# Sums of squares on ScalarE, logits read from PSUM, dummy products at the start, and a refitted order

**Profile.** One profiled execution on the slowest core, in us unless ns is written; L12 is line 12 of the kernel. 1 busy time (PEld: TensorE's weight loads), 2 busy tenths in 40 slices (PEclk: granted clock), 3 DMA queues, 4 the chain that ended last, 5 costly groups with the idle time before them and its releaser, 6 DMA issues.

```text
span 964.1 us, 21181 instructions
## 1 busy us (share of the span) xinstructions
PE 914.5 (95%) x8704; PEld 728.0 (76%) x8704; DVE 686.6 (71%) x1992; ACT 425.3 (44%) x872; POOL 285.6 (30%) x564
## 2 busy tenths in 40 slices
PE   5989999999999999999999999999999999999996
PEld 3657875799766897589966688569996679857996
DVE  5886878665588688866468778876647867786742
ACT  1437445433244745433234583543224466444331
POOL 4112253102611225321442124511152212631015
PEclk9999999999999999999999999999999999999998
DMA  6500000000000000000000000000000000000000
GB/s 198 210 7 2 1 6 5 2 1 1 10 9 6 2 1 7 3 2 2 4 10 12 1 2 4 6 2 2 1 6 7 1 1 2 1 2 2 1 1 12
DMA packets 7856, 13.38 MB, mean 14 GB/s; under 512 B 2288, under 2 KB 6512, under 8 KB 7280
## 3 DMA queue, kind: packets, MB, share of 16 engines
q1 hardware_dynamic: 7760, 12.04, 3.7%
HBM read 10.99 MB, written 1.05 MB: 12 GB/s over the span
## 4 chain that ended last, share of the span: by engine, by line
PE 80%; DVE 7%; ACT 7%; POOL 3%; issue 2%; DMA 1%; SPq 0%; POOLq 0%; DVEq 0%; ACTq 0%
PE banks L841 12%; PE banks L824 10%; PE banks L1016 6%; PE banks L964 5%; PE banks L850 5%; PE banks L1054 5%; PE banks L916 4%; PE banks L885 4%; PE banks L1006 3%; PE banks L994 3%; ACT big L385 3%; PE banks L980 2%; PE banks L987 2%; PE banks L831 2%; DVE top L580 2%; DVE big L581 2%
## 5 line engine op out<-in xcount | busy, mean ns | idle before, releaser
L580 DVE TENSOR_REDUCE top<-banks 128x8 f32<-128x960 f32 (+1 forms) x128 | 151.9, 1186 | 55.9 <-PE banks L1006 25.9
L314 POOL TENSOR_TENSOR rstd<-mean_var,powers 128x1 f32<-128x1 f32 x128 | 24.8, 194 | 519.4 <-DVE mean_var L555 519.4
L385 ACT ACTIVATE big<-banks 120x1024 f32<-120x1024 f32 (+1 forms) x128 | 129.7, 1025 | 107.2 <-PE banks L841 107.1
L581 DVE TENSOR_TENSOR big<-banks,top 128x960 f32<-128x960 f32 (+1 forms) x128 | 152.5, 1191 | 4.4
L841 PE MATMUL banks<-const,big 128*120 128x128 f32 (+1 forms) x1024 | 136.0, 278 | 2.6 <-DVE big L581 2.3
L841 PEld LDWEIGHTS banks<-const,big 128*120 128x120 f32 (+1 forms) x1024 | 113.6, 141 | 22.5 <-issue 11.6
L824 PE MATMUL banks<-extra,q_heads 32*128 32x512 f32 (+1 forms) x384 | 108.4, 641 | 3.7 <-ACT extra L390 2.0
L315 POOL TENSOR_TENSOR rstd<-rstd,powers 128x1 f32<-128x1 f32 x128 | 72.9, 570 | 10.0
L365 ACT ACTIVATE xT<-banks 128x128 f32<-128x128 f32 x80 | 22.2, 278 | 115.7 <-PE banks L785 114.8
L916 PEld LDWEIGHTS banks<-xT,weights 128*128 128x128 f32 x512 | 67.3, 192 | 2.1
L850 PE MATMUL banks<-big,v_ones 128*32 128x128 f32 (+1 forms) x1536 | 59.0, 278 | 10.2 <-ACT big L385 9.9
(11 more groups left out here) (193 smaller groups left out, 1701.5 us busy)
## 6 DMA issues: line engine op xcount, KB each, us to landing
weights<-weights_dram SPq DMA_DIRECT2D x1, 2048.0 KB, 16.4
weights<-weights_dram SPq DMA_DIRECT2D x1, 1801.0 KB, 11.2
weights<-weights_dram SPq DMA_DIRECT2D x1, 1410.0 KB, 19.4
x_in<-x_dram SPq DMA_DIRECT2D x16, 64.0 KB, 1.7
const<-c_dram SPq DMA_DIRECT2D x2, 512.0 KB, 9.4
out_dram<-xl SPq DMA_DIRECT2D x16, 64.0 KB, 1.5
const<-c_dram SPq DMA_DIRECT2D x1, 770.0 KB, 6.5
raw_rows<-rows_dram SPq DMA_DIRECT2D x3, 256.2 KB, 6.0
```

What stands on the lines that cost most here:

```text
L385: act.activation(probs[s][0:keys, :], banks[s][0:keys, :], ACT.Exp, scale=scale)\
L580: link(dve.tensor_reduce(largest, sc, AX.X, ALU.max))
L581: dve.tensor_tensor(shifted[s][:, 0:8 * keys].rearrange("p (i j t) -> p i j t", i=2, j=4), sc, largest.unsqueeze(3).to_broadcast([128, 2, ...
```

**Starting point.**

| | before |
|---|---|
| device time, median of 3 runs (lowest to highest) | 966.99 us (966.94 to 969.68) |
| the profiled execution: its time, its span | 965.93 us, 964.1 us |
| TensorE matmul busy | 914.5 us (95%) |
| TensorE weight load busy (beside the matmuls) | 728.0 us (76%) |
| VectorE busy | 686.6 us (71%) |
| ScalarE busy | 425.3 us (44%) |
| GpSimd busy | 285.6 us (30%) |
| chain that ended last: TensorE, VectorE, ScalarE, GpSimd | 80%, 7%, 7%, 3% |
| granted TensorE clock, mean | 0.995 |

**Reference program.**

```python
# layer 0: 16 experts, the best two of each row, then a shared expert
scores = softmax(xt @ gate_w.T)
top_w, top_i = top_k(scores, 2)
def _time(space): return sqrt(clip(sum(space * space, -1) + 1.0, 1e-6))
def _llinear(x, W, b):
    s = x @ W.T + b
    return concatenate([_time(s), s], -1)
def _lmlp(x, W1, b1, W3, b3, W2, b2):
    s = silu(_llinear(x, W1, b1)[..., 1:]) * _llinear(x, W3, b3)[..., 1:]
    return _llinear(concatenate([_time(s), s], -1), W2, b2)
def _lresnet(x, y, w):
    z = x + w * y
    inner = -z[..., :1] ** 2 + sum(z[..., 1:] ** 2, -1)
    return z / sqrt(clip(-inner, 1e-6))
# y starts at the origin; y = _lresnet(y, expert, weight) for both experts, then the shared one

# layer 1: 4 experts, the best one of each row
expert_idx = argmax(x @ W_router, -1)
h = gelu(einsum('th,ehi->tei', x, W1) + b1)
y = einsum('te,tei->ti', one_hot(expert_idx, 4), h) @ Wo + bo + x      # then a layer norm
```

**Modification.**

`zeros` is a new bf16 tile of 128 x 512, cleared by GpSimd as its first instruction; TensorE then multiplies it 14 times into the second bank of slot 3 before its first real step. The copies of the router logits from PSUM to `lg` by ScalarE (`e.gate`, `f.route`) are gone: VectorE and the exponential read the logits in PSUM, the negated maximum is one instruction, and the last comparison in `choose` writes the three parts of the mask itself. The three sums of squares of `e.out` go from VectorE to ScalarE as a new step `e.squares` (`Square` with `accum_out`). The order strings of all four engines are new; they are left out here.

```diff
--- before.py
+++ after.py
@@ -65,12 +65,12 @@
              "xn7", "out_ready"],
     "act": ["xT0", *attention(0, "q", "v", "probs", "oraw", "probs", "oraw", "oT"),
             "v1", "xT1", *attention(1, "q", "probs", "oraw", "probs", "oraw", "oT"), "mlp_act",
-            "xT2", "logits", "gexp", "shared_silu", "silu", "silu", "maskT", "square", "sumsT", "outsT", "time_part", "lks", "lvs",
+            "xT2", "gexp", "shared_silu", "silu", "silu", "maskT", "square", "sumsT", "outsT", "time_part", "otime_in", "lks", "lvs",
             "xT4", "gate_exp", *attention(2, "q", "v", "probs", "oraw", "probs", "oraw", "oT"),
-            "xT5", "lqs", "probs3", "probs3", "oT3", "xT6", "flg", "fmT", "fact"],
+            "xT5", "lqs", "probs3", "probs3", "oT3", "xT6", "fmT", "fact"],
     "dve": ["var0", *attention(0, "kx", "shifted", "shifted", "onorm"), "x_taken",
             "var1", *attention(1, "kx", "shifted", "shifted", "onorm"),
-            "var2", "top", "masks", "shared", "hidden", "hidden", "kept", "kept", "time_in", "otime_in",
+            "var2", "top", "masks", "shared", "hidden", "hidden", "kept", "kept", "time_in", "oes",
             "inner", "inner", "inner", "var3", "var4", "kx2", "key_gate", *attention(2, "shifted", "shifted", "onorm"),
             "var5", *attention(3, "shifted", "onorm", "shifted", "onorm"), "var6", "fchosen", "fT", "var7"],
     "pe": ["xflip0", "qkv0", *attention(0, *2 * ("scores", "flipped", "mixed"), "oflip", "oflip", "y"),
...
@@ -172,6 +172,7 @@
         cleared = stack.enter_context(nc.semaphore("cleared"))
         vv_clear = stack.enter_context(nc.semaphore("vv_clear"))
         lv_clear = stack.enter_context(nc.semaphore("lv_clear"))
+        warm = stack.enter_context(nc.semaphore("warm"))
         parts_step = stack.enter_context(nc.semaphore("parts_step"))
         parts_ready = stack.enter_context(nc.semaphore("parts_ready"))
 
@@ -181,6 +182,7 @@
         raw = sb("raw_rows", [128, nrows])
         part = sb("row_parts", [128, nrows], BF16)
         powers = sb("powers", [128, 8])
+        zeros = sb("zeros", [128, 512], BF16)
 
         def w(i, name, rows_=128):
             return W[i][0:rows_, wcol[i][0][name]]
@@ -209,7 +211,6 @@
         top = per_slot("top", [128, H])
         rsum = per_slot("rsum", [128, H])
         gate = per_slot("gate", [128, 2])
-        lg = per_slot("lg", [128, NE])
         pr = per_slot("pr", [128, NE])
         sm = per_slot("small", [128, 32])
         best = per_slot("best", [128, 8])
@@ -283,6 +284,7 @@
 
         @block.gpsimd
         def _(pool):
+            pool.memset(zeros[:, :], 0.0).then_inc(warm, 1)
             for j, value in enumerate([-0.5, 0.5, 1e-5, 1e-6, 1e-12, 1.0, 1.0, 1.0]):
                 pool.memset(powers[:, j:j + 1], value).then_inc(cleared, 1)
             for s in range(SLOTS):
@@ -408,13 +410,9 @@
                                              bias=w(1, "bm1")[:, c:c + 1])
                     ins.then_inc(ev["mlp_act"][s], 1)
 
-                def router():
-                    act.wait_ge(ev["gate"][s], nth(n, "gate"))
-                    act.activation(lg[s][:, :], b[s][1][:, 128:128 + NE], ACT.Copy).then_inc(ev["logits"][s], 1)
-
                 def router_exp():
                     act.wait_ge(ev["top"][s], nth(n, "top"))
-                    act.activation(pr[s][:, :], lg[s][:, :], ACT.Exp, bias=sm[s][:, 19:20],
+                    act.activation(pr[s][:, :], b[s][1][:, 128:128 + NE], ACT.Exp, bias=sm[s][:, 19:20],
                                    accum_out=sm[s][:, 20:21]).then_inc(ev["gexp"][s], 1)
 
                 def shared_silu():
@@ -450,6 +448,13 @@
                                              scale=sm[s][:, 3 + j:4 + j])
                     ins.then_inc(ev["time_part"][s], 1)
 
+                def output_squares():
+                    act.wait_ge(ev["oes"][s], nth(n, "oes"))
+                    for j in range(3):
+                        ins = act.activation(squares[s][:, D * j:D * j + D], oe[s][:, D * j:D * j + D], ACT.Square,
+                                             accum_out=sm[s][:, 6 + j:7 + j])
+                    ins.then_inc(ev["otime_in"][s], 1)
+
                 def wide_k_out():
                     act.wait_ge(ev["lkv"][s], nth(n, "lkv", 0))
                     act.activation(wk[s].rearrange("p (i c) -> p i c", i=2),
@@ -470,10 +475,6 @@
                     act.wait_ge(ev["oflip3"][s], nth(n, "oflip3"))
                     act.activation(woT[s], banks[s][:, :], ACT.Copy).then_inc(ev["oT3"][s], 1)
 
-                def expert_logits():
-                    act.wait_ge(ev["flogits"][s], nth(n, "flogits"))
-                    act.activation(lg[s][:, 0:NF], b[s][1][:, 128:128 + NF], ACT.Copy).then_inc(ev["flg"][s], 1)
-
                 def masked_out():
                     act.wait_ge(ev["fflip"][s], nth(n, "fflip"))
                     act.activation(mT[s][:, :], b[s][1][:, 256:320].bitcast(BF16), ACT.Copy).then_inc(ev["fmT"][s], 1)
@@ -487,15 +488,15 @@
                     **attend(0, T, HD ** -0.5),
                     "a1.v": lambda: v_out(1, C, "kv1"), "x1.xT": lambda: flip_out(1), "a1.q": lambda: q_out(1),
                     **attend(1, C, HD ** -0.5), "a1.mlp": mlp_relu,
-                    "x2.xT": lambda: flip_out(2), "e.gate": router, "e.exp": router_exp, "e.shared": shared_silu,
+                    "x2.xT": lambda: flip_out(2), "e.exp": router_exp, "e.shared": shared_silu,
                     "e.silu0": lambda: silus(0), "e.silu1": lambda: silus(1), "e.flip": masks_out, "e.square": square_all, "e.sums": sums_out, "e.oT": outputs_out,
-                    "e.time": time_part, "l.k": wide_k_out, "l.v": wide_v_out,
+                    "e.time": time_part, "e.squares": output_squares, "l.k": wide_k_out, "l.v": wide_v_out,
                     "x4.xT": lambda: flip_out(4), "a2.q": lambda: q_out(2), "a2.v": lambda: v_out(2, T, "qkv2"),
                     **attend(2, T, HD ** -0.5 / 0.1),
                     "x5.xT": lambda: flip_out(5), "l.q": wide_q_out,
                     "l.exp0": lambda: exps(3, C, LHD ** -0.5, 0), "l.exp1": lambda: exps(3, C, LHD ** -0.5, 1),
                     "l.oT": wide_o_out,
-                    "x6.xT": lambda: flip_out(6), "f.route": expert_logits, "f.mT": masked_out, "f.gelu": gelu,
+                    "x6.xT": lambda: flip_out(6), "f.mT": masked_out, "f.gelu": gelu,
                 }
 
             walk("act", steps, arrivals)
@@ -606,9 +607,9 @@
                     dve.memset(pad[s][:, :], 0.0).then_inc(ev["x_taken"][s], 1)
 
                 def top_logit():
-                    dve.wait_ge(ev["logits"][s], nth(n, "logits"))
-                    link(dve.tensor_reduce(sm[s][:, 16:17], lg[s][:, :], AX.X, ALU.max))
-                    dve.tensor_scalar(sm[s][:, 19:20], sm[s][:, 16:17], -1.0, None, ALU.mult).then_inc(ev["top"][s], 1)
+                    dve.wait_ge(ev["gate"][s], nth(n, "gate"))
+                    dve.tensor_reduce(sm[s][:, 19:20], b[s][1][:, 128:128 + NE], AX.X, ALU.max, negate=True)\
+                        .then_inc(ev["top"][s], 1)
 
                 def route():
 
@@ -669,13 +670,7 @@
                     dve.scalar_tensor_tensor(oe[s][:, 2 * D:3 * D], w(2, "s2t"), sm[s][:, 5:6], b[s][0][:, 128:256],
                                              ALU.mult, ALU.add)
                     dve.wait_ge(ev["experts"][s], nth(n, "experts"))
-                    link(dve.tensor_tensor(oe[s][:, 0:2 * D], b[s][1][:, 2 * D:4 * D], tw[s], ALU.add))
-                    for j in range(3):
-                        ins = dve.tensor_tensor_reduce(out=(junk[s][:, :], z[s][:, :], yy[s][:, :])[j],
-                                                       in0=oe[s][:, D * j:D * j + D], in1=oe[s][:, D * j:D * j + D],
-                                                       scale=1.0, scalar=0.0, op0=ALU.mult, op1=ALU.add,
-                                                       accum_out=sm[s][:, 6 + j:7 + j])
-                    ins.then_inc(ev["otime_in"][s], 1)
+                    dve.tensor_tensor(oe[s][:, 0:2 * D], b[s][1][:, 2 * D:4 * D], tw[s], ALU.add).then_inc(ev["oes"][s], 1)
 
                 def onto(k):
 
@@ -714,16 +709,16 @@
 
                 def choose():
 
-                    dve.wait_ge(ev["flg"][s], nth(n, "flg"))
-                    link(dve.tensor_reduce(sm[s][:, 16:17], lg[s][:, 0:NF], AX.X, ALU.max))
-                    link(dve.tensor_scalar(sm[s][:, 19:23], lg[s][:, 0:NF], sm[s][:, 16:17], None, ALU.is_equal))
+                    dve.wait_ge(ev["flogits"][s], nth(n, "flogits"))
+                    logits = b[s][1][:, 128:128 + NF]
+                    link(dve.tensor_reduce(sm[s][:, 16:17], logits, AX.X, ALU.max))
+                    link(dve.tensor_scalar(sm[s][:, 19:23], logits, sm[s][:, 16:17], None, ALU.is_equal))
                     link(dve.scalar_tensor_tensor(sm[s][:, 24:28], sm[s][:, 19:23], -float(NE), k32("iota_up")[:, 0:NF],
```

(42 more changed lines are left out.)

**Estimate beforehand.** The prediction took TensorE, busy 914.5 of 964.1 us, to bound the kernel. From 967.0 us it took 3 us for the start and 3 us for squares, logits and order: 961.0 us, range 955 to 966 us.

**Outcome.** About level: a run takes 0.37% less time than it did.

| | before | changed |
|---|---|---|
| device time, median (lowest to highest), runs side by side | 967.58 us (965.27 to 976.59), 22 runs | 963.72 us (961.18 to 968.48), 22 runs |
| ratio to before, 95% interval | | 0.9963 [0.9946, 0.9979] |
| the profiled execution: its time, its span | 965.93 us, 964.1 us | 961.28 us, 959.5 us |
| TensorE matmul busy | 914.5 us | 913.7 us |
| VectorE busy | 686.6 us | 670.3 us |

The changed kernel is 0.37% faster, 3.9 us by the medians. Its 22 executions fall into two groups that the mean granted clock separates: 13 with a mean clock of 0.994 to 0.998 took 961.2 to 964.3 us (median 962.9), and 9 with 0.989 to 0.991 took 965.8 to 968.5 us (median 967.9, no better than before). The profiled execution belongs to the first group.

What follows compares the result with a forecast made beforehand.

Steps and rivals of the forecast that it cites:

- The clock rises before the first images: Start, idle time before 7.92 us: fourteen dummy products of 512 columns should bring TensorE to its upper level before the first images.
- The clock then stays up: Start, 14.53 to 23.64 us: TensorE, assumed to remain at its upper level, is spared about 4 us.
- strongest way to the other side: Squares queue behind ScalarE's 1 us exponentials, key products lose 0.6 us in 16 images, clock falls before 14 us: about 975 us; slower 0.11.
- VectorE takes part of it back, so 3 us are kept: First round: VectorE, busy 3.93 of 4.00 us from 28 us and 16.94 of 20.00 from 40, limits; 3 us kept.
- Before the first scores nothing is to be had: Start, before 14.53 us: TensorE waits for images and normalisation, so the clock buys little there.
- Squares, logits and order bring 3 us: Squares to ScalarE, logits read from PSUM, refitted order: some of roughly 25 us of scattered waits become work; 3 us counted.
- The tail stays: End of the kernel: the tail after the last product is GpSimd's and does not change.

**Why the prediction was right, and where its steps missed.**

**The cause.** The change is 3.9 us faster (963.72 us against 967.58) because TensorE works at its upper clock level from the first images on, in those executions in which the dummy products keep it there. With the dummies taken out, the changed kernel took 968.24 us, no better than the kernel before (ratio 0.9987 [0.9963, 1.0010]); with nothing but dummies that hold the clock (20 at the start and ten behind the first image's projections), the kernel before took 962.19 us (0.9949 [0.9931, 0.9967]). In such an execution the four 32x512 products of the first scores take 1.13 us instead of 2.07.

**The clock rises before the first images: right.** The step said that 14 products in the idle time bring the engine to its upper level. Dummies (14 or 20) did so in all six profiled executions that have them, at 3.9 to 6.9 us.

**The clock then stays up: missed.** The prediction took this for granted in its sum and named the fall only in its strongest way to the other side. Nine of 22 executions of the changed kernel have the lower mean clock (0.989 to 0.991), and their median is 967.9 us against 962.9 us for the other 13. Where in the span these nine lost the clock no trace shows; but an execution with the same start, of the changed kernel with the squares back on VectorE, shows a course that fits: the clock rose at 3.9 us, the 14 products ended sooner for it, TensorE idled 2.13 us, and the clock was at the lower level from 10.8 to 21.0 us. With 20 products instead of 14 the idle time was 0.33 us, all six executions have a mean clock of 0.995 to 0.998, and the kernel took 962.14 us (ratio 0.9942 [0.9923, 0.9962]). The 3.9 us of the medians are thus a mixture of about 4.7 us and nothing.

The new order also goes with a clock that is kept: of 24 executions with 14 dummies in the old order (12 with the dummies alone at 967.43 us, 12 with the rest of the change at 969.32 us) none had a mean clock over 0.990, of 22 in the new order 13 had 0.994 or more. Their two traces differ: with the rest of the change the fall, at 10.3 us, lies in a wait of 2.73 us for the second image, which the new order does not have; with the dummies alone it came before that wait, at 8.7 us. That the shorter wait is the reason is thus likely but not shown.

**VectorE takes part of it back, so 3 us are kept: too low.** The prediction kept 3 of the 4 us that TensorE is spared, because VectorE is nearly full from 28 to 60 us. The 4 us were right: with the clock held at the start of the kernel before, the work that took TensorE from 14.53 to 23.64 us ran from 13.51 to 18.75 us. Then one wait of 0.39 us for VectorE shows; the third group of scores starts at 21.00 us instead of 25.28, a lead of 4.3 us. After the first round of images it was 3.7 us, in an execution whose clock fell there for 6.8 us against 3.4 us before, and 3.8 us at the end. VectorE took hardly anything back.

**Before the first scores nothing is to be had: missed.** The prediction read the wait before 14.53 us as one for images and normalisation. In good part it was one of order: VectorE took the third image's statistics second and waited 3.44 us for its load, while the second image had landed (the new string takes it at 5.79 us without a wait). With the new order and no dummies the scores start at 12.59 us instead of 14.53. The clock bought something there too: held in the old order, it brought them to 13.51 us. Clock and order together led by 7.8 us after the first round, and by 6.2 us with 20 products, in an execution with as long a fall of the clock in that round as the kernel before had.

**Squares, logits and order bring 3 us: missed, in total they bring nothing that shows.** With the clock held, the changed kernel (20 dummies) took 962.14 us and the kernel before (dummies only) 962.19 us; without dummies the changed kernel took 968.24 us against 967.52 us for the kernel before, run beside it (the interval still allows for a gain of 3.6 us). What the new order gains at the start the later rounds give back: from the first store to the end it takes 720.5 to 720.7 us in three profiled executions with the old order and the old steps, and 723.7 to 723.8 us in three of the changed kernel, with 14, 20 and no dummies. Nor did the order turn scattered waits into work: from 24 us to the last product TensorE was idle for 32.2 us before (the prediction had read roughly 25) and for 35.2 us in the changed kernel. One new wait alone, for VectorE's masked products of the first expert block near 97 us, lasts 2.46 us (0.6 us before). The squares are not the loss: on VectorE they cost some 2 us more at the same mean clock. That leaves the refitted order and the other small steps. The old order with the new steps lost 2.4 us in the later rounds, some 0.8 us without its fall of the clock there (an estimate from one trace), so most of the loss is likely the new order's; how much is open.

**The tail stays: right.** From the start of the last product to the end it is 6.8 us in both (957.31 to 964.1 us, 952.66 to 959.5 us).

**The way to the other side: one half of it came.** It had the squares stand behind ScalarE's exponentials and delay the key products by 0.6 us an image (9.6 us in all, which added to 967.0 is 976.6 us, where it says about 975): no wait of TensorE for the squares shows. Its other half, a clock that falls back before 14 us, was seen at 10.8 us with the squares on VectorE.

So the total came near the forecast (963.7 us against 961.0) partly by luck: a first round that gained more than was counted paid for later rounds that lost 3.2 us, and for nine executions without the gain.

The Trainium skill's page "TensorE: Matmul & The Clock Gate" says in Part 1, on the HAM clock gate, that activity is what releases the lower level and that the number of slow products ahead of the rise varies from run to run. The traces agree: the rise came at 3.9, 5.0, 5.3, 6.0 and (twice) 6.9 us behind the same start of dummies at 1.30 us, and at 23.4 and 24.5 us without dummies.

**What to carry to other kernels.**

Dummy products are worth what they hold, not what they raise: let them run up to the first real product and fill the gaps between the first few, and look at the clock of each execution, not of one. A median over two groups of executions hides the better half; here six more products left only the better group, in six executions (ratio to before 0.9942 instead of 0.9963; the intervals of the two overlap). And where engines follow fixed strings, look at the first steps by hand: a step that waits for a late load holds up one whose load has landed.

**What the runs showed of the hardware.**

- The clock can rise and fall again within the start: with the dummies alone it rose at 5.3 us and fell at 8.7 us, though products ran at 7.92 us and again from 8.67 us; it came back only at 25.8 us.
- An earlier rise shortens the dummies: at the upper level the same 14 products take less time (4.48 us with the rise at 3.9 us, 5.95 us with the rise at 6.9 us), and the idle time behind them grows (2.13 us against 0.66). In the new order the clock fell at 10.8 us behind 2.13 us of idle time, and was kept behind 1.10 us and behind 0.33 us (20 products); this is one trace of each, so that the idle time decides is not shown.
- Until the first change the profile has no record of the clock, and its column reads 1.00: the kernel before shows 1.00 up to 23.4 us, while its 32x512 products take 2.07 us and not 1.13. The durations tell the level there, and mean clocks of kernels with and without dummies can't be compared.
- Within the first round, where TensorE waits for VectorE or GpSimd, the clock fell for 3.4 us or 6.8 us in several runs (54.1 us before, 51.3 us with the clock held in the old order, 106.4 us without dummies). In the new order TensorE waits about 2.45 us for VectorE near 100 us, and the clock fell within 1.3 us of the end of that wait in three of four traces.
- What such a fall costs: two traces of the changed kernel that kept the clock at the start, one with a fall of 3.4 us in the first round and one without, had their first store at 237.25 and 235.69 us, 1.6 us apart.
